# A four-layer graph network on one Trainium2 core: the joined block's biases as bf16 parts and its tiles by group, the final block's sum in PSUM

## The chip, the cores and the metric

The kernel runs on one core of a Trainium2 chip. The metric is device time in microseconds, the median of several runs. The core has TensorE (PE in rows; its weight loads are PEld), VectorE (DVE), ScalarE (ACT), GpSimd (POOL) and SyncE (SP), each with its own queue of instructions taken in order, and 16 DMA engines.

## The reference

There are 3125 nodes of 256 features and 53125 edges, sorted by destination. Four layers, each with a layer normalisation and a ReLU ahead and the input added behind, follow one another. The change touches the end of layer 2 and layer 3:

```python
h = jnp.maximum(_layernorm(x), 0.0); x = x + L2(h)    # out of tmp: mean over 4 heads, weighed by a softmax
h = jnp.maximum(_layernorm(x), 0.0); x = x + L3(h)

def L2(...):
    alpha = softmax(leaky_relu(alpha_l + alpha_r, 0.01), axis=1)   # over the heads
    tmp = einsum('nh,nhd->nd', alpha[:n], xt[col[:n]])
    return broadcast of tmp to all heads
def L3(...):
    x_l = x @ W_l.T + b_l                                # 4 heads of 64
    x_r = x @ W_r.T + b_r
    s = leaky_relu(x_l[src] + x_r[dst] + e_feat, 0.2)    # all edges and one loop a node
    alpha = segment softmax over dst of einsum(s, att)
    out = segment_sum(alpha * x_l[src]) + bias
    return silu(out)
```

## The kernel before, in words

The nodes are 25 tiles of 128 rows and 256 columns, held in SBUF as x. A stage is a block: all engines begin it together, each runs its own queue, semaphores order them, and the next block begins when all are done. `pipelined(engine, steps)` writes an engine's queue: in iteration i it issues each step (lag, function) for tile i - lag, in the order of the list, so the lags set what stands ahead of what. Rings of two slots (slot = t % 2) carry a tile from engine to engine.

**The joined block** (from L1439; 1001 to 1147 us) ends layer 2 and prepares layer 3. It first folds the attention vectors into the weights and spreads the right bias over 128 rows by a TensorE product (L1508) and VectorE's copy (L1599). Then tiles go in groups of five (G2 = 5). Per group VectorE's `update` (L1627 to L1642) forms the logits, waits for ScalarE's Exp (L1541, with a table load), weighs 128x1280 gathered rows (L1639), sums the four heads with one reduction (L1640) and adds the mean to x (L1642). Per tile VectorE takes statistics (L440, L447), ScalarE the square root (L1549), VectorE reciprocal and shift (L451, L455), ScalarE the ReLU of the normalised rows into h_ring (L1555), TensorE `turn`s them (L1520), ScalarE copies the columns (L1569), and TensorE's `multiply` makes `right` and `left`, 128x260 each in its own bank (L1530, L1532), with the left bias as a one-row fp32 product (L1533). ScalarE copies `left` to h and xl_linear (L1561, L1562), VectorE's `right` adds the spread bias (L1653), and the right side is split into three bf16 parts, in turn by ScalarE's casts (L1567) and VectorE's `rest` (L1660) and `last` (L1667). SP stores x once a group (L1466) and the left side once a tile (L1468, L1469). `multiply` of tile t waits for

```python
pe.wait_ge(s3.cols_ready, t + 1)
pe.wait_ge(left_ready, t - 1)       # from the third tile on
pe.wait_ge(right_ready, t - 1)
```

**The final block** (from L2260; 1972 to 2047 us) divides by the softmax sums, joins each tile's own message (h) and its sum over edges (acc), adds the bias, applies silu and adds x, which SP loads back (L2300), and the ReLU of its normalised rows. GpSimd weighs h by head (L2314) and adds the bias row (L2319). ScalarE makes the normalised rows again (L2335) and the sigmoid (L2342). VectorE has five operations a tile: `weigh` acc (L2369), `add_own` (L2374), `add_norm` (L2378), `times` (L2382), `add_silu` (L2387).

## Time and profile before

| | us |
|---|---|
| median of 3 runs | 2045.13 (2044.76 to 2048.58) |
| the profiled execution | 2049.13 |
| its span | 2047.3 |
| PE busy | 1464.2 (72%) |
| DVE busy | 1483.5 (72%) |
| ACT busy | 709.4 (35%) |
| POOL busy | 1075.9 (53%) |

The span is the time from first to last instruction of the profiled execution. Busy shares are averages over blocks with different limits; the two changed blocks are 146 and 75 us of the span. The mean granted clock of TensorE over the span is 0.805 of its full speed. A row of a timeline gives the start from the span's begin, the duration of a run of equal instructions, the engine, the line, the operation, what it writes and reads, how many it was, and in brackets the idle time ahead of it with what ended it.

### The profile page before, as it was taken

To read this page: it belongs to the slowest core of one execution; us is meant where nothing else is said; L and a number is where in the kernel's file an instruction comes from. 1 tells how busy PE (TensorE), PEld (TensorE's weight loads), DVE (VectorE), ACT (ScalarE), POOL (GpSimd) and SP (SyncE) were. 2 spreads that over 40 slices of the span, in tenths; PEclk is the share of its full clock that TensorE was granted. 3 is DMA by queue.
4 is the path that set the end of the run, shared out by engine and by line. 5 is a ranking of instruction groups with operands and counts; after the bars stand their busy time and mean duration, and the time that the engine had idled before them with its cause. 6 is when DMAs were issued, how large, how long until landed. Compare 5 with 4: busy or idle time off the path is not lost. (4 is left out here: it accounts for less than half of the span.)

```text
span 2047.3 us, 36501 instructions
## 1 busy us (share of the span) xinstructions
PE 1464.2 (72%) x8359; PEld 914.0 (45%) x8359; DVE 1483.5 (72%) x3686; ACT 709.4 (35%) x2010; POOL 1075.9 (53%) x1237
## 2 busy tenths in 40 slices
PE   1755557666777767776556789888989898998840
PEld 0654445333333333333434455555555555555520
DVE  4787877665555555556466568888888888888789
ACT  0422246500000000002446445555555555555433
POOL 3255300277777777773270446666566666566233
PEclk9555555877777777677767899999999999999975
DMA  5567500355555555553431333343344443344121
GB/s 112 174 189 190 152 5 20 111 143 140 155 137 137 146 154 137 138 138 82 94 99 56 107 80 103 102 107 100 104 103 106 103 105 104 103 104 105 37 75 55
DMA packets 267262, 225.74 MB, mean 110 GB/s; under 512 B 166167, under 2 KB 232786, under 8 KB 266217
## 3 DMA queue, kind: packets, MB, share of 16 engines
q0 software_dynamic: 45328, 123.85, 22.1%
q1 hardware_dynamic: 205961, 82.96, 16.3%
q10 hardware_dynamic: 15808, 17.04, 2.5%
q8 instruction: 66, 1.08, 0.2%
q14 instruction: 99, 0.81, 0.1%
HBM read 188.15 MB, written 35.49 MB: 109 GB/s over the span
## 5 line engine op out<-in xcount | busy, mean ns | idle before, releaser
L1811 POOL DMA_INDIRECT arena<-l_table,src_idx x440 | 462.6, 1051 | 377.5 <-issue 121.3
L1191 POOL DMA_INDIRECT arena<-gcn_table,src_idx x440 | 418.8, 952 | 292.7 <-POOLq L1062 154.6
L1259 PE MATMUL banks<-arena,onehot 128*128 128x272 f32 x880 | 390.9, 566 | 171.5 <-issue 58.4
L1304 DVE TENSOR_TENSOR acc<-acc,banks 128x272 f32 x440 | 192.5, 438 | 237.5 <-PE banks L1259 233.7
L1259 PEld LDWEIGHTS banks<-arena,onehot 128*128 128x128 f32 x880 | 189.2, 254 | 372.7 <-DVE onehot L1269 173.1
L1973 PE MATMUL banks<-x,onehot 128*128 128x264 f32 x880 | 287.8, 425 | 58.0 <-DVE acc L2223 57.1
L2022 ACT ACTIVATE x<-banks 128x512 f32<-128x512 f32 (+1 forms) x233 | 138.9, 596 | 378.5 <-PE banks L1911 212.7
L1905 PE MATMUL banks<-xr_parts,place_ring 128*128 x1320 | 219.0, 278 | 20.0 <-issue 18.9
L1973 PEld LDWEIGHTS banks<-x,onehot 128*128 128x128 f32 x880 | 137.4, 189 | 158.5 <-issue 143.9
L2223 DVE TENSOR_TENSOR acc<-acc,banks 128x264 f32 x440 | 184.1, 418 | 27.0 <-PE banks L1973 22.9
L1221 ACT CAST xr_parts<-xr_parts 128x512 bf16<-128x512 f32 x26 | 16.1, 618 | 494.4 <-DVE xr_parts L1274 494.4
L1905 PEld LDWEIGHTS banks<-xr_parts,place_ring 128*128 128x128 bf16 x1320 | 125.9, 99 | 80.3 <-issue 30.9
L2098 DVE TENSOR_TENSOR x<-x,tile_col 128x1040 f32<-128x1040 f32 (+2 forms) x123 | 144.1, 1172 | 8.7 <-ACT x L2023 8.7
L1269 DVE TENSOR_SCALAR onehot<-iota_b,place_cols 128x128 f32<-128x128 bf16 x440 | 135.8, 309 | 13.7 <-ACT acc L1226 4.2
L1911 PE MATMUL banks<-arena,ident 128*128 128x260 f32 x440 | 136.3, 392 | 0.0
L831 PE MATMUL banks<-node_parts,place_ring 128*128 128x50 bf16 x1320 | 86.0, 215 | 69.3 <-DVE place_ring L859 66.8
L2118 DVE TENSOR_REDUCE wbuf<-x 128x16 f32<-128x1040 f32 x110 | 134.8, 1226 | 0.0
L2107 DVE TENSOR_TENSOR banks<-banks,arena 128x520 f32<-128x520 f32 x110 | 77.1, 701 | 65.9 <-PE banks L1908 65.9
L1908 PE MATMUL banks<-we_parts,place_ring 128*128 128x260 bf16 x440 | 121.4, 276 | 0.0
L2068 ACT ACTIVATE x<-arena,wbuf 128x64 f32<-128x64 f32 x440 | 116.9, 351 | 1.3 <-issue 1.3
L831 PEld LDWEIGHTS banks<-node_parts,place_ring 128*128 128x128 bf16 x1320 | 71.1, 114 | 80.7 <-issue 52.5
L2209 DVE TENSOR_TENSOR x<-arena,wbuf 128x768 f32<-128x768 f32 x110 | 103.3, 939 | 0.0
(376 smaller groups left out, 2443.5 us busy)
## 6 DMA issues: line engine op xcount, KB each, us to landing
acc<-src_rows_d SPq DMA_DIRECT2D x110, 128.0 KB, 3.7
acc<-dst_rows_d SPq DMA_DIRECT2D x110, 128.0 KB, 4.2
place_ring<-attr_parts_d SPq DMA_DIRECT2D x440, 32.0 KB, 2.0
attr_parts_d<-xr_parts ACTq DMA_DIRECT2D x26, 384.0 KB, 3.5
arena<-gcn_table,src_idx POOLq DMA_INDIRECT x440, 2.8
arena<-l_table,src_idx POOLq DMA_INDIRECT x440, 2.9
arena<-edge_attr_d SPq DMA_DIRECT2D x110, 32.0 KB
x<-terms_d SPq DMA_DIRECT2D x220, 5.0 KB
```

Source lines behind the costliest of these rows:

```text
L831: pe.matmul(bank[slot][:, u * VALS:(u + 1) * VALS], place_ring[:, slot, 0, e], node_parts[:, part, :], start=(part == 0), stop=(part == 2))
L1191: pool.indirect_dma_start(g_ring[:, t % RING, 0:FEAT], None, gcn_table, bass.IndirectOffsetOnAxis(ap=src_idx[:, t:t + 1], axis=0)).then_in ...
L1259: pe.matmul(bank[u % ACC_BANKS][:, 0:GCN_COLS], onehot[:, u, :], g_ring[:, u, :], start=True, stop=True).then_inc(summed1, 1)
L1269: dve.tensor_scalar(onehot[:, t % RING, :], iota_b[:], dst_col[:, t:t + 1], None, ALU.is_equal).then_inc(onehot1, 1)
L1304: dve.tensor_tensor(into, into, bank[t % ACC_BANKS][:, 0:GCN_COLS], ALU.add).then_inc(added1, 1)
L1811: pool.indirect_dma_start(slots[:, t % SLOTS, :], None, l3_table, bass.IndirectOffsetOnAxis(ap=src_idx[:, t:t + 1], axis=0)).then_inc(rows ...
L1905: pe.matmul(into, places, xr_parts[:, bass.ds(tiles[t // G][t % G], 1), k, :].rearrange("p a f -> p (a f)"), start=(k == 0), stop=False)
L1911: ins = pe.matmul(into, ident[:], slots[:, t % SLOTS, :], start=False, stop=True)
L1973: pe.matmul(bank[6 + t % 2][:, 0:OUT_COLS], onehot[:, t % 8, :], weighted[:, t % 8, :], start=True, stop=True).then_inc(collected3, 1)
L2022: act.activation(into[:, :, :, 0:HEAD_DIM], sums[:, :, 0:FEAT].rearrange("p i (h d) -> p i h d", h=HEADS), ACT.Relu)
L2098: return dve.tensor_tensor(rows, rows, att_cols.unsqueeze(1).broadcast_to([P, n, L3_COLS]), ALU.mult)
L2223: dve.tensor_tensor(into, into, bank[6 + t % 2][:, 0:OUT_COLS], ALU.add).then_inc(added3, 1)
```

## The change

In the joined block the two bias rows are split into three bf16 parts each on VectorE, laid into three partitions by SP, and both sides' products get a bias product of three rows in bf16; `right` is gone, the first cast and `rest` read the bank, and `multiply` waits for `rest` of two tiles ahead where it waited for `right`. The update's reduction becomes two additions. A new step `base` adds the ReLU of the normalised rows to x, so that what SP stores (per tile) already has them. `grouped` takes the place of `pipelined`: its iterations have a stride of five plus four, so a group's five tiles are begun nine iterations after the last group's. In the final block GpSimd does nothing; ScalarE weighs h by four activations a tile (VectorE every fourth tile); TensorE sums the bias row, h and acc in a bank; sigmoid and `times` read the bank; the normalised rows are already in x.

```diff
+        bias_part = [words.bitcast(BF16) for words in (
+            item_vals[0:1, 1, 1088:1348], item_vals[0:1, 1, 1348:1608], item_vals[0:1, 0, 1300:1560])]
+        bias_rows = item_vals[0:3, 0, 1040:1300].bitcast(BF16)
+        ones_b = item_vals[0:3, 0, 1560:1624].bitcast(BF16)
...
+        GAP = 4
+
+        def grouped(eng, steps):
+            stride = G2 + GAP
+            for i in range(GROUPS2 * stride + max(lag for lag, _ in steps)):
+                for lag, fn in steps:
+                    k, j = (i - lag) // stride, (i - lag) % stride
+                    if 0 <= k < GROUPS2 and j < G2:
+                        t = k * G2 + j
+                        fn(t, t % 2, t // 2)
...
+                sp.wait_ge(bias_split, 1)
+                for k in range(3):
+                    sp.dma_start(bias_rows[k:k + 1, :], bias_part[k]).then_inc(bias_placed, 16)
...
                 for t in range(NODE_TILES):
-                    if t % G2 == 0:
-                        sp.wait_ge(x3_done, t + G2)
-                        sp.dma_start(x3_d[t * P:(t + G2) * P, :].rearrange("(t p) f -> p t f", p=P), x[:, t:t + G2, :]).then_inc(x3_out, 16)
+                    sp.wait_ge(base3, t + 1)
+                    sp.dma_start(x3_d[t * P:(t + 1) * P, :], x[:, t, :]).then_inc(x3_out, 16)
                     sp.wait_ge(left_ready, t + 1)
...
-                pe.matmul(bank[6][:, 0:L3_COLS], ones[0:1, :], bias3[0:1, L3_COLS:2 * L3_COLS], start=True, stop=True
-                          ).then_inc(bias_spread, 1)
-                pe.wait_ge(bias_kept, 1)
...
                         pe.wait_ge(left_ready, t - 1)
-                        pe.wait_ge(right_ready, t - 1)
+                        pe.wait_ge(rest_ready, t - 1)
+                    else:
+                        pe.wait_ge(bias_placed, 48)
                     left, right = bank[2 + slot * 2][:, 0:L3_COLS], bank[3 + slot * 2][:, 0:L3_COLS]
                     for k in range(CHUNKS):
-                        pe.matmul(right, ht_ring[:, slot, k, :], wbuf[:, k, L3_COLS:2 * L3_COLS], start=(k == 0), stop=(k == CHUNKS - 1))
+                        pe.matmul(right, ht_ring[:, slot, k, :], wbuf[:, k, L3_COLS:2 * L3_COLS], start=(k == 0), stop=False)
+                    pe.matmul(right, ones_b, bias_rows[:, L3_COLS:2 * L3_COLS], start=False, stop=True)
                     for k in range(CHUNKS):
                         pe.matmul(left, ht_ring[:, slot, k, :], wbuf[:, k, 0:L3_COLS], start=(k == 0), stop=False)
-                    pe.matmul(left, ones[0:1, :], bias3[0:1, 0:L3_COLS], start=False, stop=True).then_inc(s3.projected, 1)
-                pipelined(pe, [(0, turn), (1, multiply)])
+                    pe.matmul(left, ones_b, bias_rows[:, 0:L3_COLS], start=False, stop=True).then_inc(s3.projected, 1)
+                grouped(pe, [(0, turn), (1, multiply)])
...
                     if t >= 2:
                         act.wait_ge(s3.turned, t - 1)
+                        act.wait_ge(base3, t - 1)
...
-                        act.wait_ge((right_ready, rest_ready, last_ready)[k], t + 1)
-                        act.copy(xr_parts[:, t, k, :], (right_ring, rest_ring, last_ring)[k][:, slot, :]).then_inc(parts_made[k], 1)
+                        act.wait_ge((s3.projected, rest_ready, last_ready)[k], t + 1)
+                        act.copy(xr_parts[:, t, k, :], (bank[3 + slot * 2][:, 0:L3_COLS], rest_ring[:, slot, :], last_ring[:, slot, :])[k]
+                                 ).then_inc(parts_made[k], 1)
...
-                exps(0)
-                pipelined(act, [(0, next_exps), (0, root), (LAG_SCALE, rows), (LAG_SCALE + 1, turned_copy), (LAG_SCALE + 2, left)]
+                grouped(act, [(0, first_exps), (0, root), (LAG_SCALE, rows), (LAG_SCALE + 1, turned_copy), (LAG_SCALE + 2, left)]
                           + [(LAG_SCALE + 3 + k, part(k)) for k in range(3)])
...
-                    c.link(dve.tensor_reduce(mean_head, acc[:, ts, 0:FEAT].rearrange("p t (h d) -> p t d h", h=HEADS), X_AXIS, ALU.add))
+                    c.link(dve.tensor_tensor(rows[:, :, 0:2, :], rows[:, :, 0:2, :], rows[:, :, 2:4, :], ALU.add))
+                    c.link(dve.tensor_tensor(mean_head, rows[:, :, 0, :], rows[:, :, 1, :], ALU.add))
...
-                    dve.tensor_tensor(right_ring[:, slot, :], bank[3 + slot * 2][:, 0:L3_COLS], bias_right, ALU.add).then_inc(right_ready, 1)
...
+                def base(t, slot, rnd):
+                    dve.wait_ge(s3.rows_ready, t + 1)
+                    dve.tensor_tensor(x[:, t, :], x[:, t, :], h_ring[:, slot, :], ALU.add).then_inc(base3, 1)
...
-                    dve.tensor_tensor(rest_ring[:, slot, :], right_ring[:, slot, :], xr_parts[:, t, 0, :], ALU.subtract
+                    dve.tensor_tensor(rest_ring[:, slot, :], bank[3 + slot * 2][:, 0:L3_COLS], xr_parts[:, t, 0, :], ALU.subtract
                                       ).then_inc(rest_ready, 1)
...
-                norm_tiles(dve, s3, [(updates, (x3_done, 0))], None, None,
-                           later=[(1 + LAG_SCALE + 3, right), (1 + LAG_SCALE + 4, rest), (1 + LAG_SCALE + 5, last)])
+                grouped(dve, [(0, updates), (0, stats), (1, variance), (2, scale), (2, minus_mean), (4, base),
+                              (LAG_SCALE + 4, rest), (LAG_SCALE + 5, last)])
...
+                def join(t, slot, rnd):
+                    if t >= 2:
+                        pe.wait_ge(silu, t - 1)
+                    pe.matmul(bank[slot][:, 0:FEAT], ones[0:1, :], last_bias, start=True, stop=False)
+                    if by_dve(t):
+                        pe.wait_ge(own_weighed_dve, (t + 1) // 4)
+                    else:
+                        pe.wait_ge(own_weighed, t + 1 - (t + 1) // 4)
+                    pe.matmul(bank[slot][:, 0:FEAT], ident[:], h[:, t, :], start=False, stop=False)
+                    pe.wait_ge(sum_weighed, t + 1)
+                    pe.matmul(bank[slot][:, 0:FEAT], ident[:], acc[:, t, 0:FEAT], start=False, stop=True).then_inc(joined, 1)
+                pipelined(pe, [(0, join)])
...
+                def weigh_own(t, slot, rnd):
+                    if not by_dve(t):
+                        for hd in range(HEADS):
+                            d = slice(hd * HEAD_DIM, (hd + 1) * HEAD_DIM)
+                            ins = act.activation(h[:, t, d], h[:, t, d], ACT.Identity, scale=share[1][:, t, hd:hd + 1])
+                        ins.then_inc(own_weighed, 1)
...
-                    act.wait_ge(biased, t + 1)
-                    act.activation(sig_ring[:, slot, :], acc[:, t, 0:FEAT], ACT.Sigmoid).then_inc(sigmoids, 1)
-                pipelined(act, [(0, norm), (2, sigmoid)])
+                    act.wait_ge(joined, t + 1)
+                    act.activation(sig_ring[:, slot, :], bank[slot][:, 0:FEAT], ACT.Sigmoid).then_inc(sigmoids, 1)
+                act.wait_ge(shares, 1)
+                pipelined(act, [(0, weigh_own), (2, sigmoid)])
...
-                pipelined(dve, [(0, weigh), (3, add_silu), (1, add_own), (1, add_norm), (2, times)])
+                pipelined(dve, [(0, weigh), (3, times), (4, add_silu)])
```

ScalarE's queue in the joined block, from the last tile of a group into the next one's first, stood so before (the casts write xr_parts, the table load and ACTIVATE on tile_col are the Exp, small is the square root):

```order
L1555 ACTIVATE arena<-x,shift,rstd 128x256
L1569 COPY arena<-banks 128x256
L1561 COPY h<-banks 128x256
L1562 COPY xl_linear<-banks 128x4
L1567 CAST xr_parts<-arena 128x260 x3
L1541 ACT_TABLE_LOAD
L1541 ACTIVATE tile_col<-tile_col 128x20
L1549 ACT_TABLE_LOAD
L1549 ACTIVATE small<-moments,eps_col 128x1
L1555 ACTIVATE arena<-x,shift,rstd 128x256
```

and stands so now:

```order
L1587 COPY arena<-banks 128x256
L1578 COPY h<-banks 128x256
L1579 COPY xl_linear<-banks 128x4
L1584 CAST xr_parts<-banks 128x260
L1584 CAST xr_parts<-arena 128x260 x2
L1578 COPY h<-banks 128x256
L1579 COPY xl_linear<-banks 128x4
L1584 CAST xr_parts<-banks 128x260
L1584 CAST xr_parts<-arena 128x260 x2
L1557 ACT_TABLE_LOAD
L1557 ACTIVATE tile_col<-tile_col 128x20
L1565 ACT_TABLE_LOAD
```

Before, the next group's roots, rows and columns followed the Exp directly, with the older tiles still in their products; now the left copies of the old group's last two tiles and their casts come out ahead of the Exp.

A steady tile on ScalarE before, where the casts behind the left copy (h, xl_linear) are of three tiles:

```order
L1549 ACTIVATE small<-moments,eps_col 128x1
L1555 ACTIVATE arena<-x,shift,rstd 128x256
L1569 COPY arena<-banks 128x256
L1561 COPY h<-banks 128x256
L1562 COPY xl_linear<-banks 128x4
L1567 CAST xr_parts<-arena 128x260 x3
```

and now; arena<-banks is the copied columns, xr_parts<-banks the first cast:

```order
L1572 ACTIVATE arena<-x,shift,rstd 128x256
L1587 COPY arena<-banks 128x256
L1578 COPY h<-banks 128x256
L1579 COPY xl_linear<-banks 128x4
L1584 CAST xr_parts<-banks 128x260
L1584 CAST xr_parts<-arena 128x260
```

The first cast now reads the bank, and still stands behind the left copies of the tile after its own.

VectorE's queue behind an update, before (x<-x,arena 128x1280 ends the update):

```order
L1642 TENSOR_TENSOR x<-x,arena 128x1280
L440 BN_STATS stat<-x 128x6
L451 RECIPROCAL rstd<-small 128x1
L455 SCALAR_TENSOR_TENSOR shift<-moments,rstd 128x1
L447 BN_AGGR moments<-stat 128x2
L1653 TENSOR_TENSOR arena<-banks,arena 128x260
L1660 TENSOR_TENSOR arena<-arena,xr_parts 128x260
L1667 TENSOR_TENSOR arena<-arena,xr_parts 128x260
L440 BN_STATS stat<-x 128x6
L451 RECIPROCAL rstd<-small 128x1
```

and now (arena<-banks,xr_parts is `rest`, arena<-arena,xr_parts is `last`):

```order
L1664 TENSOR_TENSOR x<-x,arena 128x1280
L1674 BN_STATS stat<-x 128x6
L1700 TENSOR_TENSOR arena<-banks,xr_parts 128x260
L1707 TENSOR_TENSOR arena<-arena,xr_parts 128x260
L1674 BN_STATS stat<-x 128x6
L1680 BN_AGGR moments<-stat 128x2
L1700 TENSOR_TENSOR arena<-banks,xr_parts 128x260
L1707 TENSOR_TENSOR arena<-arena,xr_parts 128x260
L1674 BN_STATS stat<-x 128x6
L1680 BN_AGGR moments<-stat 128x2
L1684 RECIPROCAL rstd<-small 128x1
L1688 SCALAR_TENSOR_TENSOR shift<-moments,rstd 128x1
```

Before, `right`, `rest` and `last` of three tiles stood in each iteration; now two `rest` and two `last` of the old group stand between the new group's first statistics and its first reciprocal.

## Rows read from the trace of the kernel before

**Rows 1.** Timeline, final block: start us, us, engine, line, op, out<-in, xcount, [idle before <-releaser].

```profile
1976.24 0.76 DVE L2369 TENSOR_TENSOR acc<-acc,arena 128x256 f32<-128x256 f32 x2
...
1979.49 0.94 DVE L2378 TENSOR_TENSOR x<-x,arena 128x256 f32<-128x256 f32 x1
...
2014.80 1.76 POOL L2319 TENSOR_TENSOR h<-h,row_b 128x256 f32<-128x256 f32 x2
...
2036.22 0.41 DVE L2382 TENSOR_TENSOR arena<-arena,acc 128x256 f32<-128x256 f32 x1
...
2042.49 0.43 DVE L2387 TENSOR_TENSOR x<-x,arena 128x256 f32<-128x256 f32 x1
```

**Rows 2.** Timeline of a steady tile of the joined block.

```profile
1076.09 0.74 PEld L1530 LDWEIGHTS banks<-wbuf,arena 128*128 128x128 f32 x4
...
1078.04 0.29 PEld L1533 LDWEIGHTS banks<-arena,ones 1*128 1x128 f32 x2 [0.34 <-issue]
...
1078.78 0.37 ACT L1561 COPY h<-banks 128x256 f32<-128x256 f32 x1 [0.46 <-PE banks L1533]
...
1078.84 0.74 PEld L1530 LDWEIGHTS banks<-wbuf,arena 128*128 128x128 f32 x4
...
1079.56 0.43 DVE L1660 TENSOR_TENSOR arena<-arena,xr_parts 128x260 f32<-128x260 f32 x1 [0.35 <-ACT xr_parts L1567]
```

**Rows 3.** Timeline, joined block, from one group of five tiles to the next.

```profile
1080.24 0.17 DVE L1627 TENSOR_TENSOR tile_col<-tile_col,acc 128x20 f32<-128x20 f32 x1
...
1081.86 1.04 ACT L1567 CAST xr_parts<-arena 128x260 bf16<-128x260 f32 x3
...
1082.91 1.28 ACT L1541 ACT_TABLE_LOAD   x1
...
1084.46 0.17 DVE L1633 TENSOR_REDUCE small<-tile_col 128x5 f32<-128x20 f32 x1 [3.41 <-ACT tile_col L1541]
...
1086.63 2.32 DVE L1640 TENSOR_REDUCE arena<-acc 128x320 f32<-128x1280 f32 x1
...
1090.46 0.42 DVE L440 BATCH_NORM_STATS2 stat<-x 128x6 f32<-128x256 f32 x1
...
1092.23 0.69 PE L1520 MATMUL banks<-ident,arena 128*128 128x128 f32 x2 [7.97 <-ACT arena L1555]
...
1097.11 0.38 ACT L1561 COPY h<-banks 128x256 f32<-128x256 f32 x1 [2.48 <-PE banks L1533]
```

**Rows 4.** Timeline, joined block: first and last group's start, and the end.

```profile
1031.40 0.43 DVE L440 BATCH_NORM_STATS2 stat<-x 128x6 f32<-128x256 f32 x1
...
1034.23 1.47 PE L1520 MATMUL banks<-ident,arena 128*128 128x128 f32 x4 [12.59 <-ACT arena L1555]
...
1114.30 0.42 DVE L440 BATCH_NORM_STATS2 stat<-x 128x6 f32<-128x256 f32 x1
...
1146.46 0.29 DVE L1676 COPY tile_col<-row_b 128x256 f32<-128x256 f32 x1
```

**Rows 5.** Timeline, edge stage: four ScalarE activations of 128x64.

```profile
1958.82 1.05 ACT L2068 ACTIVATE x<-arena,wbuf 128x64 f32<-128x64 f32 x4
```

**Rows 6.** Timeline, edge stage: products whose weight load changes its number of rows.

```profile
1956.00 0.50 PE L1932 MATMUL banks<-xr_parts,ident_b 128*128 128x260 bf16 x3
...
1957.06 0.30 PEld L1934 LDWEIGHTS banks<-h,ident 128*128 128x128 f32 x2 [0.34 <-issue]
...
1957.38 0.41 PEld L1935 LDWEIGHTS banks<-xl_linear,ident 128*128 128x128 f32 x2
```

**Rows 7.** Timeline, joined block, ahead of the groups: VectorE's copy of the bias.

```profile
1019.77 0.43 DVE L1599 COPY arena<-banks 128x260 f32<-128x260 f32 x1 [1.38 <-PE banks L1508]
```

**Rows 8.** Windows: us, busy (xcount) by engine, PEclk, DMA share, GB/s.

```profile
905.00:906.00 1.00, 0.32 (x1) 0.35 (x2) 0.17 (x1) 0.00 (x0) 0.70 (x2) 0.66 0.46 131
...
911.00:912.00 1.00, 0.64 (x2) 0.30 (x2) 0.59 (x2) 0.00 (x0) 0.83 (x1) 1.00 0.63 145
...
1094.00:1095.00 1.00, 1.00 (x4) 0.80 (x3) 0.93 (x5) 0.63 (x2) 0.00 (x0) 0.50 0.12 14
```

More of the change, by code:

```diff
@@ L1403, in build @@
         xl_linear = sb("xl_linear", [P, NODE_TILES, HEADS])
-        right_ring, rest_ring, last_ring = [
-            item_vals[:, 0, k * 2 * L3_COLS:(k + 1) * 2 * L3_COLS].rearrange("p (s f) -> p s f", s=2) for k in range(3)]
-        right_ready = sem("right_ready")
+        rest_ring, last_ring = [
+            item_vals[:, 0, k * 2 * L3_COLS:(k + 1) * 2 * L3_COLS].rearrange("p (s f) -> p s f", s=2) for k in range(2)]
+        GAP = 4
[7 more added lines that the diff above has]
+                        fn(t, t % 2, t // 2)
+        base3 = sem("base3")
         left_ready = sem("left_ready")
@@ L1597, in _ @@
                 dve.sem_inc(fold3_read, 1)
[L1598 to L1600 removed]
+                c.mark(dve.tensor_copy(ones_b, ones[0:3, :]))
+                c.link(dve.tensor_copy(bias_part[0], bias3))
+                c.link(dve.tensor_tensor(bias3, bias3, bias_part[0], ALU.subtract))
+                c.link(dve.tensor_copy(bias_part[1], bias3))
+                c.link(dve.tensor_tensor(bias3, bias3, bias_part[1], ALU.subtract))
+                c.link(dve.tensor_copy(bias_part[2], bias3))
+                dve.sem_inc(bias_split, 1)
                 dve.wait_ge(patterns_drawn, 2)
@@ L2308, in _ @@
                 sp.wait_ge(written, 16 * NODE_TILES)
-            @block.gpsimd
-            def _(pool):
-                def weigh(t, slot, rnd):
-                    pool.tensor_tensor(heads_view(h[:, t, :]), heads_view(h[:, t, :]), head_scale(1, t), ALU.mult
-                                       ).then_inc(own_weighed, 1)
-                def add_bias(t, slot, rnd):
-                    pool.wait_ge(own_weighed, t + 1)
-                    pool.tensor_tensor(h[:, t, :], h[:, t, :], row_b[:], ALU.add).then_inc(own_biased, 1)
-                pool.wait_ge(final_loads, 16)
-                pool.wait_ge(shares, 1)
-                pipelined(pool, [(0, weigh), (1, add_bias)])
+            @block.tensor
+            def _(pe):
+                pe.wait_ge(final_loads, 16)
+                def join(t, slot, rnd):
+                    if t >= 2:
+                        pe.wait_ge(silu, t - 1)
[8 more added lines that the diff above has]
+                pipelined(pe, [(0, join)])
             @block.scalar
```

68 lines of the change are left out of this document (32 added, 36 removed).

## The prediction

> **What bounds the kernel now.** Two stretches change, so I read the timeline of each instead of the shares over the whole span. The final block comes first [rows 1]. VectorE's first weighing of a sum begins at 1976.24 us and its last addition ends at 2042.49 + 0.43 = 2042.92. VectorE has five 128x256 operations a tile there and is never waiting for long. The point to see is the duration: such an operation takes 0.76 to 0.94 us while GpSimd weighs and biases its own 25 tiles (1.76 us for its last two operations, begun at 2014.80), and 0.41 to 0.43 afterwards. The block is 66.7 us long, and it is bound by VectorE, slowed beside GpSimd.
>
> Then a steady tile of the joined block [rows 2]. The weight load of `right` begins at 1076.09 and again at 1078.84: 2.75 us a tile, with TensorE busy throughout except 0.34 us ahead of the bias row. The copy of `left` starts 0.04 us after the product ends (1078.74, since the next weight load of `right` starts at 1078.84 behind the next turn), and VectorE's `rest` starts 0.78 us behind that copy, being released by ScalarE's first cast. So a tile is bound by TensorE, and ScalarE and VectorE work beside it.
>
> Last the edge between two groups of five tiles [rows 3]. The update of the next group starts on VectorE at 1080.24, but its Exp waits on ScalarE until the casts of older tiles are out and a table load of 1.28 us has run (1082.91). The sums follow at 1084.46, with the reduction of 2.32 us among them, and the new group's first statistics at 1090.46. TensorE had stood idle 7.97 us when it turned a tile at 1092.23, and the first product after that, at half clock, ends at 1097.11. A group takes 1114.30 - 1090.46 = 23.8 us [rows 3, 4]: four tiles of 2.75 and 12.8 across the edge. From the first group's statistics to the last's are 1114.30 - 1031.40 = 82.9 us, and the block ends at 1146.75 [rows 4].
>
> **The final block.** GpSimd's work and three of VectorE's five operations a tile go; four Identity activations of 128x64 come to ScalarE for three tiles in four (1.05 us for four such in the edge stage [rows 5]); TensorE gets three products a tile. VectorE keeps weigh, times and add_silu and a quarter of the own weighings, 3.25 x 0.42 = 1.4 us at most, some 1.1 at their spacing; ScalarE has 0.75 x 1.05 + 0.3 = 1.1. TensorE has the most. Its price is bounded by rows of fp32 products in the late edge stage [rows 6]: a weight load that changes its number of rows waits 0.34 us first and then takes 0.29 to 0.30 for its two passes; one that keeps it runs beside the product before and costs 0.41 to 0.44. A join changes from one row to 128 and back, so 0.63 + 0.63 + 0.44 = 1.7 us a tile. The own weighing (1.05) and two joins at half clock (some 2.25 each, an estimate from 1.7 and the doubled stages of [rows 3]) put the second join's end at 1976.24 + 1.05 + 4.5 = 1981.8; 23 more give 1981.8 + 39.1 = 2020.9; sigmoid, times and addition add 1.3, so 2022.2 against 2042.92: **-20.7**. Its bounds: 0.44 for each of the three, 1.3 a tile, gives -29.5; 2.0 a tile (the stall three times, or the ScalarE part late) -14; half clock throughout, some 2.65 a tile, +2.4. I take 1.7, since the row that changes its number of rows is the same case. The x3 loads and the one-row bias load cost nothing: VectorE's addition of x at 1979.49 already had the first of them, and the new use of x lags by four tiles.
>
> The page "TensorE: Matmul & The Clock Gate" of the Trainium skill says, in its opening table, that the queue pulls weight loads ahead of products in flight; by that no load would wait, the tile would cost 1.3, and the time would be some 2058. The stall of 0.34 at each change of rows [rows 2, 6] says that it does not hold there.
>
> **The joined block, ahead of its groups.** TensorE's spreading of the right bias and VectorE's copy of it (0.43, after 1.38 of waiting [rows 7]) go, 1.8 us. Six links on VectorE for the bf16 parts come, some 3.0 to 3.4. The first update is late by 1.2 to 1.5, and gains 1.05 from the reduction (2.32 becomes two additions, 0.85 + 0.52 by the pace of 1280 elements in 1.49 [rows 3]). So the first statistics come at 1031.6. The three row transfers are covered by the update: the first product is 8 us behind it. The 25 stores of x, instead of 5, are issued by SP between the stores it has, 0.4 us each, beside a TensorE step of nearly 4; nothing waits for them before the block's end.
>
> **The steady tile.** `right` leaves VectorE, and with it one full-clock fp32 bias product leaves TensorE: a product is 1078.04 - 1076.09 = 1.95 us up to the bias [rows 2], and two bf16 bias products at some 0.28 (a bf16 group of three passes is 0.50 [rows 6]) make 2.5. But what TensorE waits for changes. Before, product t waited for `right` of t-2, one VectorE operation behind its product. Now it waits for `rest` of t-2, because the bank is read until then. `rest` of t-2 waits for the first cast of t-2; that cast stands on ScalarE behind the left copies of t-1; those wait for product t-1. So **every product from a group's third on waits for the product ahead of it to end, and then for a chain**: 0.04 to the left copy, 0.78 from there to the start of `rest`, 0.43 for `rest`, 0.05 back to TensorE [rows 2]: 1.30 us. A turn fits into it. The step is 2.5 + 1.3 = 3.8, and from first to second, without the chain, 2.7. A group's four steps are 2.7 + 3 x 3.8 = 14.1 where there were 11.0. Bounds for the chain: 0.9 (spacing of 0.34 a step instead of whole durations) and 1.6 (both left copies in full, 0.37 + 0.17, ahead of a whole cast).
>
> **The edge of a group.** A group is now drained before the next is updated. The Exp stands on ScalarE behind the left copies of the group's last tile and three casts, then the table load: its end is 0.04 + 0.5 + 3 x 0.34 + 1.28 = 2.82 behind the last product; VectorE then does 0.17 + 0.2 + 0.2 and 1.5 + 0.85 + 0.52 + 1.41, 4.95 in all. Statistics are 7.8 behind the last product. From there to the first turn the new order lets VectorE put rest, last, rest, last, last of the old group between the statistics, and puts ScalarE's casts between the roots, each behind the other engine: three round trips of some 1.9 (0.42 + 0.34 + 0.34 + 0.34 + 0.18 and a root of 0.30), 5.8 us, where the first group, with nothing older, needs 1034.23 - 1031.40 = 2.8 [rows 4]. Copy and a product at half clock (from the turn at 1092.23 to 1097.11 are 4.9 [rows 3]; less the dearer bias, and the copy later by a root) add 5.3: 11.1. For the first group 8.5.
>
> **The sum.** First group 8.5 + 14.1 + 7.8 = 30.4, each later 11.1 + 14.1 + 7.8 = 33.0, taken as 32.5 for spacing shorter than whole durations. The last statistics come at 1031.6 + 30.4 + 3 x 32.5 = 1159.5; the last product 11.1 + 14.1 later, 1184.7; casts, rest and the tail (the constants of tile_col at the end [rows 4]) 4.0: 1188.7 against 1146.75, **+42**. With the bounds (chain 0.9 and ramp 4: +28; chain 1.6 and ramp 7: +50). Net +42 - 20.7 = +21.3: the profiled 2049.13 would be 2070.4, and as it lies 4.0 above the median of 2045.13, the median comes to **2066**.
>
> The page "ScalarE: Activation LUTs" of the Trainium skill, What ACT_TABLE_LOAD costs, gives about 1.28 us for a load and 1.38 more to drain ahead of it. The load here is 1.28, and the casts ahead end as it begins [rows 3]. By the page the drained edge would cost 1.4 more in each of four groups, some 2072; the trace has only the load.
>
> **The rivals.** A measurement can tell this kernel from no change at about 0.2%, 4 us.
> A, **faster**: the chain is hidden after all and the ramp goes as in the first group. Then a group saves 3 x 1.1 and four of them 2.7 more, -27, the joined block is at +15, and the net -6: 2039. It decides at a group of 27.7 us: shorter, and the final block's gain wins. For it: TensorE bounded the tile before and has less to do. Against it: the order of ScalarE, where the left copies stand ahead of the cast.
> B, **half clock**: TensorE is now idle in each step. The window with TensorE 0.32 busy has a granted clock of 0.66, that with 0.64 busy has 1.00, and after an edge it is 0.50 [rows 8]. The new steps, with 2.5 + 0.4 of 3.8 busy, are nearer the second. If the clock stays at half in the gaps, a step costs up to 2.1 more, 42 in all; in part of them 2075 to 2108.
> C, **the final block gives little**: cold or stalled there, 2073 to 2089.
> D, the two cancel, with the chain at its low end and the joins at 1.3: 2043 to 2049.
>
> **How the numbers follow.** The forecast 0.62 (its own range 2050 to 2080), A 0.13, B 0.14, C 0.06, D 0.05. Slower are the forecast, B and C: 0.82; faster A, 0.13; same D, 0.05. The range takes in the forecast, D, most of C and of B up to 2090: 2043 to 2090, with A and the worst of B left out.
>
> **What would show it.** Right: the first weight load of `right` follows the bias product of the tile before by some 1.3 us of idle, ended by VectorE's `rest`; group periods of 30 to 34; GpSimd not busy after 1972; joins at 1.7 in the final block and VectorE's 128x256 at 0.41. Wrong: a step of 2.7 to 3.0 throughout, or a ramp of 3 in each group (A); a clock of 0.50 across steps (B); joins over 2 (C).

## The result and the profile after

The changed kernel takes 2114.4 us in the median (2112.4 to 2126.46, 4 runs) against 2046.86 (2044.76 to 2049.58, 4 runs): ratio 1.0331, with a 95% interval of 1.0311 to 1.0351. It is slower, as forecast, but by 67.5 us where 21 were forecast, and outside the forecast range. The profiled run of after, 2112.4 us with a span of 2110.6, is 63.3 longer than that of before. First the row of the engines from the page of after (busy us, share of the span, instructions):

```profile
PE 1551.5 (74%) x8507; PEld 950.9 (45%) x8507; DVE 1440.6 (68%) x3652; ACT 715.5 (34%) x2061; POOL 1038.2 (49%) x1187
```

TensorE is busy 87 us longer than before (1464.2). Where the 63.3 us lie is read from the ends of the two blocks. The timeline of after (start us, us, engine, line, op, out<-in, xcount, [idle before <-releaser]): the first statistics and the end of the joined block, then the first weighing and the last addition of the final block:

```profile
1031.78 0.75 DVE L1674 BATCH_NORM_STATS2 stat<-x 128x6 f32<-128x256 f32 x2
...
1194.95 0.29 DVE L1716 COPY tile_col<-row_b 128x256 f32<-128x256 f32 x1
...
2025.34 1.10 DVE L2416 TENSOR_TENSOR acc<-acc,arena 128x256 f32<-128x256 f32 x3
...
2105.01 0.76 DVE L2425 TENSOR_TENSOR x<-x,arena 128x256 f32<-128x256 f32 x2
```

They answer to [rows 4] and [rows 1]. The joined block begins its groups at 1031.78 (1031.40 before) and ends at 1195.24 (1146.75): **+48.5**. From first weighing to last addition the final block takes 2105.77 - 2025.34 = 80.4 us (66.7 before): **+13.7**. The two make 62.2 of the 63.3 us.

A steady step of the joined block (from one tile's product to the next one's), same view, answers to [rows 2]:

```profile
1082.40 1.11 PE L1545 MATMUL banks<-wbuf,arena 128*128 128x260 f32 x4 [0.99 <-ACT arena L1587]
...
1084.74 0.28 PE L1549 MATMUL banks<-arena 3*128 3x260 bf16 x1
...
1085.05 0.37 ACT L1578 COPY h<-banks 128x256 f32<-128x256 f32 x1 [2.68 <-PE banks L1549]
...
1085.38 0.39 ACT L1584 CAST xr_parts<-banks 128x260 bf16<-128x260 f32 x1
...
1085.80 0.43 DVE L1700 TENSOR_TENSOR arena<-banks,xr_parts 128x260 f32<-128x260 f32 x1 [2.88 <-ACT xr_parts L1584]
...
1086.38 1.11 PE L1545 MATMUL banks<-wbuf,arena 128*128 128x260 f32 x4 [1.36 <-DVE arena L1700]
```

The product at 1082.4 is followed by the next at 1086.38, 3.98 us later. In between the bias product ends the tile, the left copy follows it, the first cast follows the copies, `rest` (L1700) the cast, and TensorE, idle 1.36 us, is released by `rest`: the chain of the prediction, link by link.

The edge between two groups, same view, answers to [rows 3]:

```profile
1089.03 0.37 ACT L1578 COPY h<-banks 128x256 f32<-128x256 f32 x1 [2.65 <-PE banks L1549]
...
1090.38 1.28 ACT L1557 ACT_TABLE_LOAD   x1
...
1091.92 0.17 DVE L1654 TENSOR_REDUCE small<-tile_col 128x5 f32<-128x20 f32 x1 [4.63 <-ACT tile_col L1557]
...
1097.07 0.43 DVE L1674 BATCH_NORM_STATS2 stat<-x 128x6 f32<-128x256 f32 x1
...
1102.90 0.69 PE L1533 MATMUL banks<-ident,arena 128*128 128x128 f32 x2 [13.91 <-ACT arena L1572]
...
1108.54 0.37 ACT L1578 COPY h<-banks 128x256 f32<-128x256 f32 x1 [3.50 <-PE banks L1549]
...
1123.21 0.37 ACT L1578 COPY h<-banks 128x256 f32<-128x256 f32 x1 [2.65 <-PE banks L1549]
```

From the last product's left copy (1089.03) to the first statistics (1097.07) it is 8.04 us, from there to the first product's left copy 11.47 (TensorE's first turn has been idle for 13.91), and from the first to the last left copy of a group, 1108.54 to 1123.21, 14.67. A group takes 34.2 where it took 23.8.

The final block, a join in its middle, same view:

```profile
2034.71 1.22 PE L2357 MATMUL banks<-arena,ones 1*128 1x256 f32 x2
...
2035.86 0.50 PEld L2362 LDWEIGHTS banks<-h,ident 128*128 128x128 f32 x2 [0.65 <-issue]
...
2036.88 1.06 PE L2364 MATMUL banks<-acc,ident 128*128 128x256 f32 x2
...
2037.86 0.50 PEld L2357 LDWEIGHTS banks<-arena,ones 1*128 1x128 f32 x2 [0.65 <-issue]
...
2038.45 0.42 DVE L2420 TENSOR_TENSOR arena<-arena,banks 128x256 f32<-128x256 f32 x1 [2.06 <-ACT arena L2385]
```

From one bias product to the next weight load of the bias are 2037.86 - 2034.71 = 3.15 us, and so it is for all 23 steps from the second tile on (the first takes 5.73). Each change of the number of rows costs 0.65 us ahead of the weight load; `times`, at 2038.45, has been waiting 2.06 us for the sigmoid. GpSimd is idle and VectorE's operations take 0.42, as forecast; but TensorE is the bound, and slow. Why, the windows of after show (us, busy and count of PE, PEld, DVE, ACT, POOL, then the granted clock PEclk, DMA share, GB/s):

```profile
1106.00:1108.00 2.00, 2.00 (x6) 1.22 (x5) 0.00 (x0) 0.00 (x0) 0.00 (x0) 0.56 0.00 0
...
1112.00:1114.00 2.00, 1.39 (x6) 0.90 (x7) 0.76 (x2) 0.76 (x3) 0.00 (x0) 1.00 0.43 132
...
2021.00:2023.00 2.00, 0.32 (x1) 0.32 (x2) 1.34 (x6) 0.14 (x1) 0.00 (x0) 0.89 0.12 20
2023.00:2025.00 2.00, 0.90 (x2) 0.17 (x1) 1.54 (x5) 0.32 (x2) 0.00 (x0) 0.50 0.65 230
...
2050.00:2060.00 10.00, 10.00 (x21) 5.08 (x19) 3.61 (x10) 3.05 (x11) 0.00 (x0) 0.50 0.13 43
```

In the joined block the clock rises from half while TensorE runs a group's first two products without a pause (busy 2.00 of 2 us, clock 0.56 on the way up), and in the steps with the chain, busy 1.39 of 2 us, it is 1.00, that is 2.4 GHz. At the start of the final block the clock falls (0.89 in one window, 0.50 in the next): TensorE waits 2.12 us for the bias row there and, behind one bias product, 2.51 for the first weighed tile. From 2027 to 2100 TensorE is never idle by the profile, and the clock is 0.50 in every window: 1.2 GHz for the whole block. (The profile models when a product ends; the waits of 0.65 us ahead of the weight loads count as busy there.)

### The profile page after: what moved, and what is told of

Read it like the earlier page. It is cut to its first block and busy times, and to the rows that moved or that the text cites. A ratio compares the mean times of both kernels' runs of the same rounds, so it can differ in the third digit from the quotient of the medians.

```text
span 2110.6 us, 36739 instructions
## 1 busy us (share of the span) xinstructions
PE 1551.5 (74%) x8507; PEld 950.9 (45%) x8507; DVE 1440.6 (68%) x3652; ACT 715.5 (34%) x2061; POOL 1038.2 (49%) x1187
## 5 line engine op out<-in xcount | busy, mean ns | idle before, releaser
L1259 PE MATMUL banks<-arena,onehot 128*128 128x272 f32 x880 | 395.5, 570 | 166.8 <-issue 61.9
L1945 PEld LDWEIGHTS banks<-xr_parts,place_ring 128*128 128x128 bf16 x1320 | 126.0, 99 | 80.6 <-issue 31.2
```

What stands on the lines that cost most here:

```text
L1259: pe.matmul(bank[u % ACC_BANKS][:, 0:GCN_COLS], onehot[:, u, :], g_ring[:, u, :], start=True, stop=True).then_inc(summed1, 1)
L1945: pe.matmul(into, places, xr_parts[:, bass.ds(tiles[t // G][t % G], 1), k, :].rearrange("p a f -> p (a f)"), start=(k == 0), stop=False)
```

## The experiments

Two theories stood behind the +48.5: the chain over left copies, cast and `rest` stretches the step, and the drained edge adds the rest. For the final block three stood against each other: few rows in the bias product, the waits at changes of rows, and the history (a block begun at half clock stays there). Each run but the last two edits one block, so that the other one is a control. Times over a block are taken from the same two instructions as above, since totals carry more: the unchanged stretch between the two blocks alone took 827 to 836 us. The first eight edits ran once each. The unedited final block took 80.1 to 80.4 us in all three runs that left it alone; the unedited joined block 163.1 to 164.2 in four of five and 176.0 in the fifth (warmed), so that a few us there are within what one run can differ by.

### cast_first: the first cast ahead of the left copies

```diff
-                grouped(act, [..., (LAG_SCALE + 1, turned_copy), (LAG_SCALE + 2, left)]
-                          + [(LAG_SCALE + 3 + k, part(k)) for k in range(3)])
+                grouped(act, [..., (LAG_SCALE + 1, turned_copy), (LAG_SCALE + 2, part(0)), (LAG_SCALE + 2, left)]
+                          + [(LAG_SCALE + 3 + k, part(k)) for k in range(1, 3)])
```

> Edit: in the joined block of the changed kernel the first cast of a tile is issued ahead of the left copies of that tile, not behind those of the tile after it. Theory (the chain over left copies, cast and rest is what stretches a step): steps from a group's third tile on fall from 3.97 us to 2.6 to 2.8, the group period from 34.1 to about 30.4, the joined block ends some 18 us sooner, the run at about 2096. Rival (the drained edge between groups is all that costs, the step is bound by TensorE or ScalarE anyway): steps stay above 3.5, gain under 6 us. The final block is left as it is, at some 80 us from first weighing to last addition, and is a control.

Measured: 2099.74 us. Timeline, products and statistics of two groups:

```profile
1090.59 0.43 DVE L1674 BATCH_NORM_STATS2 stat<-x 128x6 f32<-128x256 f32 x1
...
1106.76 1.04 PE L1545 MATMUL banks<-wbuf,arena 128*128 128x260 f32 x4
...
1109.51 1.04 PE L1545 MATMUL banks<-wbuf,arena 128*128 128x260 f32 x4
...
1122.71 0.43 DVE L1674 BATCH_NORM_STATS2 stat<-x 128x6 f32<-128x256 f32 x1
...
1152.57 0.43 DVE L1674 BATCH_NORM_STATS2 stat<-x 128x6 f32<-128x256 f32 x1
```

The step is 1109.51 - 1106.76 = 2.75 us. Groups take 32.12 and 29.86 (1090.59, 1122.71, 1152.57); the longer one ran its second product at half clock too. The block, from first statistics to end, takes 145.8 us against 163.5: -17.7, the 18 that the theory gave the chain. The final block stayed at 80.4. Moving one cast removes the chain.

### no_gap: groups not drained

```diff
-        GAP = 4
+        GAP = 0
...
-                def first_exps(t, slot, rnd):
-                    if t % G2 == 0:
-                        exps(t // G2)
+                def next_exps(t, slot, rnd):
+                    if t % G2 == G2 - 1 and t + 1 < NODE_TILES:
+                        exps((t + 1) // G2)
...
-                grouped(act, [(0, first_exps), (0, root),
-                grouped(act, [(0, first_exps), (0, root), ...]
+                exps(0)
+                grouped(act, [(0, next_exps), (0, root), ...]
```

> Edit: in the joined block of the changed kernel the gap of four iterations between groups is 0 and the Exp is issued where the kernel before had it; the rest is unchanged. Theory (drained edge and chain add up): steps inside a group stay at 3.97 us, the edge between groups shrinks to about that of before, the group period is 28 to 29 against 34.1, the block ends some 21 us sooner, the run at about 2093. Rival (the chain alone: once it stands, the edge hides nothing more): period 32 or more, gain under 8 us. The final block is unchanged and a control.

Measured: 2111.59 us; the block takes 157.7, -5.8, and a group 31.5 to 33.8. That is within what one run of this block can differ by, so the sign of the gain is not shown; that the 21 us of the theory did not come is. The rival's figures came out, nearly (it had 32 or more a group), but for a reason that neither had. Timeline:

```profile
1083.76 2.07 PE L1545 MATMUL banks<-wbuf,arena 128*128 128x260 f32 x4 [0.74 <-DVE arena L1701]
...
1089.88 2.07 PE L1545 MATMUL banks<-wbuf,arena 128*128 128x260 f32 x4 [0.74 <-DVE arena L1701]
```

A step is 1089.88 - 1083.76 = 6.12 us, not 3.97, and the products themselves take 2.07 where they took 1.1. The window between the two waits for `rest` (0.74):

```profile
1084.00:1089.00 5.00, 5.00 (x12) 2.57 (x12) 0.92 (x5) 1.48 (x6) 0.00 (x0) 0.50 0.16 41
```

The clock is 0.50. In the changed kernel a group begins with two products that nothing holds up, in which the clock rises, and the steps with their gaps keep it; without the gap each product is held by the chain from the start, and the clock does not rise before the group's last tiles. So little is gained by taking the drained edge away alone. That the chain is what keeps the clock down here is an argument so far; the next run tests it.

### no_gap_cast_first: both

The two edits above together.

> Edit: both changes to the joined block at once: no gap between the groups and the first cast ahead of the left copies. The theory of the chain says that without it TensorE is busy through a group, so that its clock does not stay at 0.50 as it did without the gap alone: steps of 2.7 to 2.8 us, a group period of 22 to 25, the joined block ends at 1140 to 1152, the run at 2064 to 2076 with the final block unchanged. Rival (without the gap the clock stays low whatever the casts do): steps of about 5, a period of 29 or more, the run at 2095 or more.

Measured: 2067.19 us. Timeline:

```profile
1077.34 1.04 PE L1545 MATMUL banks<-wbuf,arena 128*128 128x260 f32 x4
...
1079.94 0.20 PEld L1533 LDWEIGHTS banks<-ident,arena 128*128 128x128 f32 x2 [0.26 <-ACT arena L1572]
...
1080.22 1.12 PE L1545 MATMUL banks<-wbuf,arena 128*128 128x260 f32 x4
```

The products take 1.04 to 1.12 again, which is full clock, without the gap and without the chain. The step is 2.88 (2.75 only in the last group), a group 23.0 to 24.9, and the block takes 1148.18 - 1032.26 = 115.9 us, against 115.35 (1146.75 - 1031.40) before. -17.7 and -5.8 alone, -47.5 together: what is left of the change to the joined block (bf16 biases, no `right`, two additions for a reduction, 25 stores, `base`) comes out even. The weight load of TensorE's turn at 1079.94 has been waiting 0.26 us for ScalarE's ReLU (L1572): by now that ReLU sets the step as much as TensorE does.

### bias_64rows: a bias product with 64 rows

```diff
-        last_bias = rings[0:1, 512:512 + FEAT]
+        last_bias = rings[0:64, 512:512 + FEAT]
...
-                    pe.matmul(bank[slot][:, 0:FEAT], ones[0:1, :], last_bias, start=True, stop=False)
+                    pe.matmul(bank[slot][:, 0:FEAT], ones[0:64, :], last_bias, start=True, stop=False)
...
+                dve.wait_ge(final_loads, 16)
+                dve.tensor_scalar(last_bias, row_b[0:64, :], 1.0 / 64, None, ALU.mult).then_inc(bias_cut, 1)
```

> Edit: in the final block of the changed kernel the bias product has 64 rows (64 rows of a 64th of the bias, against ones) where it had one; the weight load still changes its number of rows twice a tile, so the stalls stay. Theory of few rows (the one-row product is why the granted clock never leaves 0.50): the clock rises, a tile costs 1.7 to 1.9 us against 3.15, the run is at about 2080. Theory of stalls (the idle time at each change of rows keeps the clock low): the clock stays at 0.50, 3.1 to 3.2 a tile, the run within 4 us of 2114. Theory of history (a block begun at half clock stays there): the same as stalls.

Measured: 2118.66 us, 80.4 us for the final block and 3.15 a tile, as with one row. A window:

```profile
2050.00:2060.00 10.00, 10.00 (x21) 5.11 (x19) 3.61 (x10) 3.99 (x15) 0.00 (x0) 0.50 0.13 43
```

One row is not the cause by itself; 64 do the same.

### bias_128rows: all products of a join with 128 rows

```diff
-                sp.dma_start(last_bias, io["l3_bias"][:, 2 * FEAT:3 * FEAT]).then_inc(final_loads, 16)
+                sp.dma_start(row_b[:], io["l3_bias"][:, 2 * FEAT:3 * FEAT].broadcast_to([P, FEAT])).then_inc(final_loads, 16)
...
-                    pe.matmul(bank[slot][:, 0:FEAT], ones[0:1, :], last_bias, start=True, stop=False)
+                    pe.matmul(bank[slot][:, 0:FEAT], ident[:], row_b[:], start=True, stop=False)
```

> Edit: in the final block of the changed kernel the bias is spread over 128 rows by its load and multiplied by the identity, as the other two products are; no weight load changes its number of rows. Theories of few rows and of stalls: the clock rises to 1.00, a tile costs about 1.3 us, bound by TensorE or, at 1.1 to 1.3, by ScalarE and VectorE, and the run is at about 2070. Theory of history (begun at half clock, it stays there): the clock stays at 0.50 and a tile costs some 2.6 us, the run at about 2100. The joined block is unchanged and a control.

Measured: 2069.6 us, 36.8 us for the final block. Timeline, then windows:

```profile
2040.46 0.59 PE L2356 MATMUL banks<-row_b,ident 128*128 128x256 f32 x2
...
2041.76 0.60 PE L2356 MATMUL banks<-row_b,ident 128*128 128x256 f32 x2
```

```profile
2025.00:2030.00 5.00, 3.10 (x7) 2.52 (x8) 2.75 (x8) 3.87 (x13) 0.00 (x0) 0.50 0.98 324
...
2040.00:2050.00 10.00, 10.00 (x48) 8.36 (x48) 9.06 (x26) 8.18 (x32) 0.00 (x0) 1.00 0.32 107
```

A tile is 1.30 us, TensorE's three products with nothing between them. The block begins at 0.50, as that of the changed kernel does, and rises; so beginning low is not enough to stay low.

### warmed: TensorE busy ahead of the joins

```diff
+                for k in range(24):
+                    pe.matmul(bank[4][:, 0:P], ident[:], ident[:], start=True, stop=True)
                 pe.wait_ge(final_loads, 16)
```

> Edit: in the final block of the changed kernel TensorE runs 24 extra products of the identity by itself ahead of the first join, so that it comes to the joins busy and not from idle; the joins with their one-row bias product are unchanged. Theory of history (the block begins from idle at half clock and never gets out): the clock goes to 1.00 ahead of the joins and stays, a tile costs 1.7 to 1.9 us against 3.15, the run is some 30 us shorter, 2080 to 2086. Theory of stalls or few rows (the joins themselves hold it down): the clock falls to 0.50 within the first tiles and a tile costs 3.1 to 3.2; the run within 8 us of the changed kernel.

Measured: 2088.43 us; the final block takes 2081.80 - 2036.25 = 45.6 us. (The total is above the expected one since the joined block, which is as in the changed kernel, took 176.0 in this run for 163.5: its steps were 3.97 as there, its group beginnings were longer at half clock.) Timeline, then a window:

```profile
2032.34 5.60 PE L2353 MATMUL banks<-ident 128*128 128x128 f32 x48 [0.89 <-PEq L1838]
...
2044.74 0.69 PE L2359 MATMUL banks<-arena,ones 1*128 1x256 f32 x2
...
2046.43 0.69 PE L2359 MATMUL banks<-arena,ones 1*128 1x256 f32 x2
```

```profile
2050.00:2060.00 10.00, 10.00 (x37) 5.70 (x36) 6.99 (x20) 7.00 (x26) 0.00 (x0) 1.00 0.24 81
```

The extra products cover the idle time in which the clock of the changed kernel fell. The same joins, with the same one-row product, cost 1.69 us a tile, and the clock stays at 1.00 to the end. So the history decides for this pattern: it keeps a clock that is up, and does not raise one that is down.

### bias_by_fours: as many one-row products, fewer changes of rows

```diff
                 def join(t, slot, rnd):
-                    if t >= 2:
-                        pe.wait_ge(silu, t - 1)
-                    pe.matmul(bank[slot][:, 0:FEAT], ones[0:1, :], last_bias, start=True, stop=False)
+                    if t % 4 == 0:
+                        for u in range(t, min(t + 4, NODE_TILES)):
+                            if u >= 8:
+                                pe.wait_ge(silu, u - 7)
+                            pe.matmul(bank[u % 8][:, 0:FEAT], ones[0:1, :], last_bias, start=True, stop=False)
```

with banks t % 8 for t % 2 in the other products, the sigmoid and `times`.

> Edit: in the final block of the changed kernel the one-row bias products of four tiles are issued in a row, into four of eight banks, ahead of their joins, so that the weight load changes its number of rows twice in four tiles and not eight times; as many one-row products as before. Theory of stalls: the clock rises to 1.00, a tile costs 1.2 to 1.4 us, the run is at 2070 to 2076. Theory of few rows: the clock stays at 0.50, a tile costs 2.1 to 2.6 for the waits that are gone, the run at 2090 to 2100.

Measured: 2075.59 us, 39.5 us for the final block. Windows:

```profile
2030.00:2035.00 5.00, 5.00 (x13) 3.65 (x12) 2.12 (x7) 4.70 (x15) 0.00 (x0) 0.50 1.10 350
...
2040.00:2050.00 10.00, 10.00 (x45) 7.86 (x44) 8.06 (x23) 7.48 (x29) 0.00 (x0) 1.00 0.24 80
```

The clock rises in between, while the first eight products of 128 rows run in a row; a tile then costs 1.39 on average. That is what the theory of stalls expected, yet the next run speaks against it.

### stalled_128rows: waits, but no change of rows

```diff
-                    pe.matmul(bank[slot][:, 0:FEAT], ident[:], row_b[:], start=True, stop=False)
+                    pe.matmul(bank[slot][:, 0:FEAT], ident[:], row_b[:], start=True, stop=False).then_inc(one_done, 1)
+                    pe.wait_ge(one_done, 2 * t + 1)
```

on top of bias_128rows, and the same behind the second product.

> Edit: as the run with the bias spread over 128 rows, but TensorE waits after each of the first two products of a join for that product's end, so that it idles where the changed kernel idles and all products have 128 rows. Theory of stalls: the clock stays at 0.50 and a tile costs 2.8 to 3.6 us, the run at 2100 to 2125. Theory of few rows: the clock rises to 1.00 and a tile costs 1.6 to 2.2, the run at 2078 to 2095.

Measured: 2078.6 us, 53.8 us for the final block. Timeline, then windows:

```profile
2018.60 1.22 PE L2357 MATMUL banks<-row_b,ident 128*128 128x256 f32 x2 [5.27 <-DMA row_b<-in_l_bias]
...
2019.88 0.50 PEld L2363 LDWEIGHTS banks<-h,ident 128*128 128x128 f32 x2 [0.77 <-PE banks L2357]
...
2037.09 0.59 PE L2357 MATMUL banks<-row_b,ident 128*128 128x256 f32 x2
...
2039.04 0.60 PE L2357 MATMUL banks<-row_b,ident 128*128 128x256 f32 x2
```

```profile
2020.00:2022.00 2.00, 1.94 (x4) 1.13 (x5) 0.00 (x0) 1.98 (x6) 0.00 (x0) 0.50 1.09 360
...
2026.00:2028.00 2.00, 1.84 (x7) 0.98 (x6) 1.09 (x3) 1.32 (x6) 0.00 (x0) 1.00 0.38 132
```

At half clock the products that wait start 1.28 us apart (2018.60, 2019.88), further than in the changed kernel (0.98 to 1.15); their weight loads wait 0.77 us twice a tile, longer than the 0.65 there; and the clock rises all the same. A tile then costs 1.95. Waits alone do not hold the clock down. What is left is the pattern itself: an fp32 product of fewer than 128 rows as every third one, shown with 1 and with 64 rows, never left half clock, while the same products behind each other in fours did. Changes of rows are not enough by themselves either: in the joined block the weight loads go from 128 to 3 rows and back twice a tile, that is four changes in 5.04 us at half clock (no_gap_cast_first, products begun at 1067.91 and 1072.95), against two in 3.15 in the changed kernel's final block, and the clock rises all the same, within these two products. Its few-row products are short bf16 ones, though, and no run changes only that: what the chip counts stays open.

### all_three and biases_last: a version ahead of both kernels

all_three is the changed kernel with no_gap, cast_first and bias_128rows.

> Edit: the changed kernel with no gap between groups, the first cast ahead of the left copies, and the final bias over 128 rows. If the three blocks' findings add up, the joined block ends within 3 us of where it ended in the kernel before (1146.75) and the final block takes 36 to 38 us from first weighing to last addition against 66.7: the run is some 27 us under the kernel before, at 2016 to 2028, faster by 1 to 1.4 per cent. If the final block's gain is tied to what its run found by chance (a clock that rose early), the gain is half of that.

Measured: 2019.86 us (2018.48 to 2027.31, 5 runs) against 2049.79 (2046.17 to 2052.32, 8 runs) for the kernel before: ratio 0.9861, with a 95% interval of 0.9841 to 0.9882, so it is 1.4 per cent shorter. The joined block takes 1143.60 - 1028.72 = 114.9, the final block 36.8. The findings add up.

biases_last also puts the two bias products of the joined block side by side:

```diff
                         pe.matmul(right, ht_ring[:, slot, k, :], wbuf[:, k, L3_COLS:2 * L3_COLS], start=(k == 0), stop=False)
-                    pe.matmul(right, ones_b, bias_rows[:, L3_COLS:2 * L3_COLS], start=False, stop=True)
                     for k in range(CHUNKS):
                         pe.matmul(left, ht_ring[:, slot, k, :], wbuf[:, k, 0:L3_COLS], start=(k == 0), stop=False)
+                    pe.matmul(right, ones_b, bias_rows[:, L3_COLS:2 * L3_COLS], start=False, stop=True)
                     pe.matmul(left, ones_b, bias_rows[:, 0:L3_COLS], start=False, stop=True)
```

> Edit: as the run with all three, and in the joined block the two three-row bias products of a tile stand next to each other behind the four others, so that the weight load changes to three rows once a tile and not twice. If TensorE sets the step (2.75 us with two waits of 0.34), a step falls to about 2.4, the joined block ends 6 to 9 us sooner and the run is at 2008 to 2020. If the loop over ScalarE and VectorE sets it by now, the step stays at 2.7 to 2.8 and the run is within 3 us of the one with all three.

Measured: 2013.07 us (2010.34 to 2016.61, 5 runs): ratio 0.9824 to before, interval 0.9807 to 0.9840. The joined block takes 1137.55 - 1029.59 = 108.0, 6.9 less than in all_three. But not in the way that was expected. Timeline:

```profile
1073.77 0.44 PE L1533 MATMUL banks<-ident,arena 128*128 128x128 f32 x2 [0.28 <-ACT arena L1572]
...
1074.04 1.12 PE L1545 MATMUL banks<-wbuf,arena 128*128 128x260 f32 x4
...
1076.92 1.12 PE L1545 MATMUL banks<-wbuf,arena 128*128 128x260 f32 x4
```

In the middle of a group the step is still 2.88, with TensorE idle 0.28 us ahead of the turn until ScalarE's ReLU is done: the loop over the engines sets it, as the rival said. The gain lies elsewhere. Half of it, 3.4 us, comes behind the last group's statistics (30.7 us to the end against 34.1). The other half lies in the earlier groups, whose steps in mid-group are unchanged, so in their first products at half clock; how much of that is the saved wait (0.66 us at half clock) and how much an earlier rise of the clock, the runs do not part.

## Why the prediction was wrong

**The joined block ahead of its groups: right.** First statistics at 1031.6 forecast, 1031.78 measured.

**The chain in the steady tile: right.** 1.3 us and a step of 3.8 forecast; 1.36 idle and 3.98 measured (the product itself took 2.62, not 2.5). cast_first, which removes only this, gives back 17.7 us.

**The edge of a group: right, slightly low.** 7.8, 11.1 and 14.1 forecast, 8.04, 11.47 and 14.67 measured; a group of 32.5 (33.0 before my rounding down "for spacing shorter than whole durations", which was not warranted) against 34.2. First group 30.4 against 31.2, tail 4.0 against 3.8. +42 forecast, +48.5 measured, inside the bounds of +28 to +50.

**The page "ScalarE: Activation LUTs" of the Trainium skill**, What ACT_TABLE_LOAD costs, would have made the table load dearer by a drain of 1.38 us. The trace does not agree: the load begins at 1090.38, 0.02 behind the casts, and VectorE reads the Exp's result 1.54 later; 1.28 is all that the trace has for the load, as before.

**The final block: the failed step.** It is the sentence on "the own weighing (1.05) and two joins at half clock ... 23 more": it took for granted that TensorE reaches full clock within the first two joins. It never did, and the block that was forecast as a gain became a loss; the sign of the whole came out right since the joined block's loss, forecast larger than that gain, did come. 1.7 us a tile was the right price at full clock, as warmed shows with 1.69 and a block of 45.6 us, where the forecast's 2022.2 - 1976.24 made 46.0. At half clock a tile cost 3.15, so (3.15 - 1.7) x 23 = 33 of the 34.4 us between -20.7 and +13.7. Why the clock stayed down is shown in part: it is the one-row product as every third one, entered at half clock (bias_128rows and warmed each take away one of the two, and the clock is up); what in such products the chip counts is open.

**The bound for half clock was mis-sized as well**: 2.65 a tile and +2.4. I had doubled the work and left most of the waits; the waits at changes of rows double too (0.34 to 0.65 us), and a join is 1.15 + 1.02 + 0.98. With 3.15 it would have been 1.05 + 25 x 3.15 + 1.3 = 81.1 us against 66.7, +14.4, and with the joined block's +42 the time 2101.5. Nearly all of the rest to 2114.4 is the 6.5 us missing in the joined block and 6.0 of the median: the forecast took 4.0 off the profiled run, while the changed kernel's median lies 2.0 above its own.

**Sums that are off by tenths**, without weight for the outcome: 1.3 a tile makes -29.9 and not -29.5, 2.65 throughout +1.9 and not +2.4, the parts of the update add up to 4.85 and not 4.95, and the first group's 2.8 and 5.3 make 8.1 where 8.5 was taken.

**The rivals.** A (the chain hidden) did not come: every step from a group's third tile on shows the chain. B put half clock into the joined block, with the gaps as its cause; there the clock stayed at 1.00 in the steps with gaps, and one edit away, in no_gap, it was 0.50 across steps with gaps. C (the final block cold) came, and went past the end of its range: it had 0.06, because I read the last window of [rows 8], busy 1.00 at a clock of 0.50, as the first microseconds after an idle time and nothing more. The window of after with TensorE busy 10.00 of 10 us and a clock of 0.50 says that it can be more.

**The page "TensorE: Matmul & The Clock Gate" of the Trainium skill** says in its opening table that weight loads are pulled ahead of products in flight. Where the number of rows stays, the trace agrees: bias_128rows runs a tile in 1.30, the price that this rule gave. Where it changes, the trace does not: the load waited 0.33 us at full clock (warmed) and 0.65 at half (after).

## What to carry to other kernels

Before a product on few rows is placed between products on all 128, look at what clock the stretch begins with: here the same joins cost 1.69 or 3.15 us, and spreading the bias over 128 rows cost one broadcast load and made it 1.30. When a consumer comes to read a bank directly, ask which instruction stands ahead of its first reader on the reader's own queue; one cast behind the next tile's copies made a pipeline of two slots serial. And an edit that gains little alone (-5.8 us here) can be worth five times that on top of another (-29.9 on top of cast_first) when a clock lies between them, so read the granted clock of each stretch before dropping one.

## What the runs showed of the hardware that was not expected

- TensorE can be busy in every microsecond of the profile and stay at 1.2 GHz: 10.00 of 10 us at a granted clock of 0.50, through some 75 us, with a one-row or a 64-row fp32 product as every third. All five runs with that pattern begun at half clock show it (80.1 to 80.4 us for the block). Begun at 2.4 GHz, the pattern with one row stayed there for 40 us, in one run.
- The wait ahead of a weight load that changes its number of rows is longer at the lower clock: 0.33 to 0.34 us at 1.00, 0.65 to 0.66 at 0.50. Behind the short bf16 product of three rows it was less, 0.23 at 0.50 (no_gap_cast_first).
- Waits between products of 128 rows, 1.28 us from start to start at half clock, did not keep the clock from rising (one run).
